# Patch embedding and first norm inside the block of all stages of a two-layer transformer kernel

**Profiler page.** How to read it: one execution, slowest core, us unless ns; L and a number is a source line. 1 busy time by engine, 2 the same in 40 slices (tenths; PEclk the granted TensorE clock), 3 DMA queues, 4 the chain that set the end, 5 groups by cost and what they waited for, 6 DMA issues and landing times.

```text
span 1167.3 us, 33992 instructions
## 1 busy us (share of the span) xinstructions
PE 1107.0 (95%) x13103; PEld 917.9 (79%) x13103; DVE 718.9 (62%) x2223; ACT 757.9 (65%) x3351; POOL 568.9 (49%) x858
## 2 busy tenths in 40 slices
PE   5689998899999999989999999999999999999898
PEld 4569887777777556448999999999899899898677
DVE  8435655666766304357877777877777777776201
ACT  1145554777777534528888887887788888787321
POOL 2124675554454685427655446555456555546200
PEclk9869998999999999999999999999999999999999
DMA  8133002100000000000000000000000000000000
GB/s 261 30 61 70 1 2 51 33 1 2 2 2 2 1 1 1 1 22 28 3 3 3 3 3 2 3 3 3 2 3 3 3 3 3 3 2 3 1 31 31
DMA packets 34737, 19.86 MB, mean 17 GB/s; under 512 B 24593, under 2 KB 32017, under 8 KB 34577
## 3 DMA queue, kind: packets, MB, share of 16 engines
q1 hardware_dynamic: 34432, 17.20, 5.5%
q10 hardware_dynamic: 144, 0.49, 0.1%
HBM read 15.12 MB, written 1.77 MB: 14 GB/s over the span
## 4 chain that ended last, share of the span: by engine, by line
PE 83%; DVE 5%; ACT 3%; issue 1%; POOL 0%; DVEq 0%; ACTq 0%; POOLq 0%
PE banks L1762 8%; PE banks L1814 7%; PE banks L1774 7%; PE banks L1830 5%; PE banks L1542 5%; PE banks L1802 4%; PE banks L1849 4%; PE banks L2213 3%; PE banks L2170 3%; PE banks L1807 3%; PE banks L1202 2%; PE banks L1239 2%; PE banks L1854 2%; PE banks L1260 2%; PE banks L1015 2%; PE banks L1790 2%
## 5 line engine op out<-in xcount | busy, mean ns | idle before, releaser
L2137 POOL TENSOR_TENSOR e_W<-e_W,e_RS 128x384 f32<-128x384 f32 x256 | 205.1, 827 | 263.1 <-DVE e_RS L2018 263.1
L1954 ACT ACTIVATE e_W<-banks,e_MX 128x128 f32<-128x128 f32 x768 | 268.9, 389 | 16.6 <-DVE e_MX L2006 15.1
L1954 ACT ACTIVATION_READ_ACCUMULATOR e_W<-banks,e_MX 128x1 f32 x768 | 176.2, 229 | 0.0
L1948 ACT COPY e_PT<-banks 128x512 f32<-128x512 f32 x128 | 70.0, 588 | 75.0 <-PE banks L1814 74.7
L1814 PE MATMUL banks<-ident,e_W 128*128 128x128 f32 x768 | 108.1, 275 | 2.6 <-POOL e_W L2137 1.4
L1762 PE MATMUL banks<-XT,e_wqk 128*128 128x141 f32 x768 | 106.4, 288 | 2.0 <-ACT e_K L1943 1.8
L1516 POOL TENSOR_TENSOR f_W<-f_W,e_RS 128x423 f32<-128x423 f32 x64 | 56.3, 891 | 93.3 <-DVE e_RST L1495 83.0
L1762 PEld LDWEIGHTS banks<-XT,e_wqk 128*128 128x128 f32 x768 | 96.1, 190 | 4.3 <-issue 2.5
L1774 PE MATMUL banks<-e_wv,XT 128*128 128x192 f32 (+1 forms) x512 | 95.1, 329 | 0.0
L1814 PEld LDWEIGHTS banks<-ident,e_W 128*128 128x128 f32 x768 | 87.0, 143 | 6.4 <-DVE e_ON L2043 3.2
L2006 DVE TENSOR_REDUCE e_MX<-banks 128x3 f32<-128x384 f32 x128 | 65.4, 552 | 41.3 <-PE banks L1802 41.3
(11 more groups left out here) (323 smaller groups left out, 2735.6 us busy)
## 6 DMA issues: line engine op xcount, KB each, us to landing
xp<-in_patches_dram SPq DMA_DIRECT2D x4, 768.0 KB, 8.9
H<-in_h_dram SPq DMA_DIRECT2D x1, 1728.0 KB, 11.1
out_dram<-H SPq DMA_DIRECT2D x6, 288.0 KB, 2.3
m_hid<-in_e_gu_dram SPq DMA_DIRECT2D x1, 1536.0 KB, 8.8
m_hid<-in_e_o_dram SPq DMA_DIRECT2D x4, 192.0 KB, 6.1
e_wqk<-in_e_qk_dram SPq DMA_DIRECT2D x8, 96.0 KB, 2.6
e_wqk<-in_e_qk_dram SPq DMA_DIRECT2D x24, 32.0 KB, 2.3
e_wv<-in_e_v_dram SPq DMA_DIRECT2D x4, 192.0 KB, 2.7
```

The lines of the kernel that those rows point to most:

```text
L1948: nc.scalar.copy(PT[:, 4 * u:4 * u + 4, :], bank[4 + u][:, 0:4 * P]).then_inc(s_pa, 1)
L1954: ex = nc.scalar.activation(W[n % 2][:, t, :], bank[i][:, x * P:(x + 1) * P], ACT.Exp, bias=MX[:, t:t + 1], accum_out=SM[n % 2][:, t:t + 1])
L2137: nc.gpsimd.tensor_tensor(x, x, RS[n % 2][:, 3 * i:3 * i + 3].unsqueeze(2).broadcast_to([P, 3, P]), ALU.mult).then_inc(s_nm, 1)
```

**Timings so far.**

| | before |
|---|---|
| median of 3 runs | 1170.02 us |
| the profiled execution's own time | 1169.02 us |
| its span | 1167.3 us |
| TensorE matmuls busy | 1107.0 us (95%) |
| VectorE / ScalarE / GpSimd busy | 718.9 / 757.9 / 568.9 us |
| chain that ended last, on TensorE | 83% |

**Task.**

```python
p = x.reshape(B, C, h, PATCH, w, PATCH).transpose(0, 2, 4, 3, 5, 1).reshape(B, h * w, 768)
y = jnp.einsum('bnd,de->bne', _layernorm(p, ln1_g, ln1_b), W_proj)      # embedding: norm, 768 -> 192,
patches = _layernorm(y, ln2_g, ln2_b)                                   # norm
x = jnp.concatenate([patches, txt], ...)                                # 16 x 141 x 192
...
# layer 0, attention, on the normed tokens; the kernel folds W_q W_k, W_v W_proj and W_q W_gp beforehand
qkv = x @ W_qkv + b_qkv
q, k, v = jnp.split(qkv, 3, axis=-1)
attn = softmax(jnp.einsum('bnd,bmd->bnm', q, k) * scale)
gw = softmax(q @ W_gp)
weights = attn * (a + (1.0 - a) * jnp.einsum('bng,bmg->bnm', gw, gw))
out = jnp.einsum('bnm,bmd->bnd', weights, v) @ W_proj + b_proj
...
# then: attention and feed-forward part of layer 0, four experts of windowed attention in layer 1,
# and its feed-forward part 192 -> 768 -> 192 with GELU and a residual
```

**Modification.** The embedding's and the first norm's code moves into the block of all stages, and the two ends of phase (with their barriers) go. The weights of the first attention (`a_wqkv`, `a_wproj`, `a_wgp`) are loaded right after the patches, ahead of the text rows of `H`; TensorE turns them ahead of the first embedding transpose and folds them ahead of the first embedding matmul, with other banks. The first norm goes by four groups, one for each pair of embedding tiles (0 to 3, 4 to 8, 9 to 12, 13 to 17). Tiles 0 to 8 are transposed around the last embedding matmuls, and tiles 9 to 17 during samples 1 to 7 of the first attention. In the last part the turn of the last two tiles goes behind the second half of the first `up`, and their forward transposes one group later. The many semaphores of the norms become nine shared ones (most of the diff's lines; left out here).

```diff
         a_wqkv, a_wproj, a_wgp = esb("a0_wqkv", [P, 2, 3 * C]), esb("a0_wproj", [P, 2, C]), esb("a0_wgp", [P, 2, GP])
+        a_qt, a_kt, a_vt = esb("a0_wqT", [P, 2, C + 1]), esb("a0_wkT", [P, 2, C + 1]), esb("a0_wvT", [P, 2, C + 1])
...
                     sp.dma_start(xp[:, 2 * q:2 * q + 2, :],
                                  d["patches"].rearrange("(t p) n -> p t n", p=P)[:, 2 * q:2 * q + 2, :]
                                  ).then_inc(s_p[q], 16)
+                for dst, src in ((a_wqkv, "a0_qkv"), (a_wproj, "a0_proj"), (a_wgp, "a0_gp")):
+                    sp.dma_start(dst[:, :, :], d[src]).then_inc(w_a0, 16)
...
-        end_phase()
...
-        def residual_norm(src, finish, save, twice, affine, beside=None, twin=False):
...
-            end_phase()
...
+        RING = 5
+        xn1 = [tsb(f"n1_xn{i}", [P, C]) for i in range(RING)]
         tok.close()
+        s_x1, s_f1, s_e1 = phase_sem(["norm1_normed", "norm1_transposed", "norm1_evacuated"])
+        G1 = [range(9 * q // 2, 9 * (q + 1) // 2) for q in range(PAIRS)]
+        forward1_at = {1: (9, 10), 2: (11, 12), 3: (13,), 4: (14,), 5: (15,), 6: (16,), 7: (17,)}
+
+        def first_stats(dve, q):
+            dve.wait_ge(s_hd[q], PLACED[q])
+            for i in G1[q]:
+                nc.vector.bn_stats(stats[:, i, :], H[:, i, :]).then_inc(s_nst, 1)
+            for i in G1[q]:
+                dve.wait_ge(s_nst, i + 1)
+                nc.vector.bn_aggr(mv[:, i, :], stats[:, i, :]).then_inc(s_nmv, 1)
...
+        def first_norm(dve, tiles):
+            dve.wait_ge(s_npw, next(g for g in G1 if tiles[-1] in g)[-1] + 1)
+            for i in tiles:
+                if i >= RING:
+                    dve.wait_ge(s_f1, i - RING + 1)
+                nc.vector.tensor_scalar(xn1[i % RING][:, :], H[:, i, :], mv[:, i, 0:1], rstd[:, i:i + 1], ALU.subtract,
+                                        ALU.mult).then_inc(s_x1, 1)
+
+        def first_forward(pe, dst, i):
+            pe.wait_ge(s_x1, i + 1)
+            nc.tensor.transpose(dst[:, 0:P], xn1[i % RING][:, 0:P], ident[:, :])
+            nc.tensor.transpose(dst[0:C1, P:2 * P], xn1[i % RING][:, P:C], ident[:, :]).then_inc(s_f1, 1)
+
+        def first_evacuate(act, src, i, last):
+            act.wait_ge(s_f1, last + 1)
+            nc.scalar.copy(XT[:, 0, i * P:(i + 1) * P], src[:, 0:P])
+            nc.scalar.copy(XT[0:C1, 1, i * P:(i + 1) * P], src[0:C1, P:2 * P]).then_inc(s_e1, 1)
...
         def load_late(sp):
+            sp.wait_ge(s_e1, TILES)
             load_up(sp, m_w1, d["f_w1"], w_ffn)
...
             with nc.Block() as block:
...
+                    for q in range(1, PAIRS):              # VectorE
+                        norm_embedded(q)
+                        first_stats(dve, q - 1)
+                        if q < PAIRS - 1:
+                            first_norm(dve, G1[q - 1])
...
+                    mm.then_inc(st_bd, 1)                  # TensorE
+                    fold_a0_turn(pe)
+                    pe.wait_ge(st_fm, PK)
+                    pe.wait_ge(st_one, 1)
+                    transpose(0)
+                    for t in range(PT_TILES):
+                        if t + 1 < PT_TILES:
+                            transpose(t + 1)
+                        if t == 0:
+                            fold_a0_products(pe)
+                        elif t == 2:
+                            pe.wait_ge(s_ae, 6)
+                        elif t == PT_TILES - 1:
+                            for i in G1[0]:
+                                first_forward(pe, FIRST_AT[i], i)
+                        embed(t)
+                    pe.wait_ge(st_yo, PT_TILES - 2)
+                    for i in G1[1]:
+                        first_forward(pe, FIRST_AT[i], i)
...
+                    fold_a0_turned(act)                    # ScalarE
+                    for t in range(PT_TILES):
+                        if t == 2:
+                            fold_a0_evacuate(act)
+                        act.wait_ge(st_tr, t + 1)
...
+                    for g in G1[0:2]:
+                        for i in g:
+                            first_evacuate(act, FIRST_AT[i], i, g[-1])
...
                     pe.wait_ge(sa_set, 3)                  # TensorE, first attention
+                    pe.wait_ge(s_ae, 6)
+                    pe.wait_ge(s_e1, G1[1][-1] + 1)
+                    pe.wait_ge(st_yo, PT_TILES)
                     map_keys(0)
...
                         transpose_weights(n)
+                        if n in forward1_at:
+                            for k, i in enumerate(forward1_at[n]):
+                                first_forward(pe, B_GP[:, (1 - k) * 2 * P:(2 - k) * 2 * P], i)
...
                             finish(n - 1)                  # VectorE
+                        if n + 1 in forward1_at:
+                            first_norm(dve, forward1_at[n + 1])
+                        if n == 1:
+                            first_stats(dve, PAIRS - 1)
...
                             up_part(g, m, 0, 0, P, True, False)      # TensorE, last part
-                        if g == 0:
-                            back_rest()
-                        if g == 1:
+                        if g == 2:
                             forward_rest()
                         for m in range(HM):
                             up_part(g, m, 1, m % 2 * C1, C1, False, True).then_inc(s_up, 1)
+                        if g == 0:
+                            back_rest()
...
                             else:                                    # in down
-                                pe.wait_ge(s_xe, TILES - 2 + 2 * t)
+                                pe.wait_ge(s_nra, T5 + TILES)
+                                pe.wait_ge(s_gc, B)
+                            if g == 1 and j < 2:
+                                pe.wait_ge(s_nev, T5 + TILES)
...
-                        if g == 0:                                   # ScalarE
-                            act.wait_ge(s_ft, TILES)
+                        if g == 1:
+                            act.wait_ge(s_nft, T5 + TILES)
                             for k, i in enumerate((TILES - 3,) + REST):
```

More of the change, by code:

```diff
@@ L151, in fusion_kernel @@
         s_w, = phase_sem(["tok_weights"])
+        N1, N2, N3, N4, N5 = (k * TILES for k in range(5))
+        T2, T3, T5 = (k * TILES for k in range(3))
+        s_nst, s_nmv, s_nve, s_npw = (sem(f"norm_{x}") for x in ("stats", "meanvar", "variance", "pow"))
+        s_nbt, s_nra, s_nxn, s_nft, s_nev = (sem(f"norm_{x}") for x in (
+            "back_transposed", "residual_added", "normed", "transposed", "evacuated"))
         s_aug = sem("padding_zeroed")
@@ L543, in fusion_kernel, with tsb @@
-        a_qt, a_kt, a_vt = esb("a0_wqT", [P, 2, C + 1]), esb("a0_wkT", [P, 2, C + 1]), esb("a0_wvT", [P, 2, C + 1])
-        a_g, a_vp, a_gq = esb("a0_G", [P, 2, C + 1]), esb("a0_VP", [P, 2, C]), esb("a0_GQ", [P, 2, GP])
+        def tsb(name, shape):
+            return tok.enter_context(nc.sbuf_tensor(name, shape, F32))
+        tokws = tsb("tokws", [P, PK, C])
+        bnp = tsb("bnp", [P, PT_TILES, 12])
+        mvp = tsb("mvp", [P, PT_TILES, 2])
+        ve = tsb("ve", [P, PT_TILES])
+        rp = tsb("rp", [P, PT_TILES])
@@ new lines, in fusion_kernel @@
+        bny = tsb("bny", [P, PT_TILES, 6])
+        mvy = tsb("mvy", [P, PT_TILES, 2])
+        vy = tsb("vy", [P, PT_TILES])
+        ry = tsb("ry", [P, PT_TILES])
+        xpt = [tsb(f"xpt{i}", [P, PK, P]) for i in range(2)]
+        xpn = [tsb(f"xpn{i}", [P, PD]) for i in range(4)]
+        brow = tsb("brow", [1, C])
+        one1 = tsb("one1", [1, P])
+        Y = tsb("Y", [P, PT_TILES, C])
+        (st_h, st_bn, st_mv, st_ve, st_rp, st_fm, st_bd, st_bc, st_nrm, st_tr, st_ev, st_mm, st_ybn, st_ymv, st_yve, st_ry,
+         st_yg, st_yo, st_one) = phase_sem([
+            "text_loaded", "patch_stats", "patch_meanvar", "patch_variance", "patch_rstd",
+            "tok_scaled", "bias_product", "bias_row", "patch_normed", "patch_transposed", "patch_evacuated",
+            "embedded", "embed_stats", "embed_meanvar", "embed_variance", "embed_rstd", "embed_scaled",
+            "embed_done", "tok_ones"])
@@ new lines, in fusion_kernel, with patch_rows @@
+        s_hd = phase_sem([f"embed_placed{q}" for q in range(PAIRS)])
+        def patch_rows(sample):
+            done = 0
+            while done < NPATCH:
+                p0 = (sample * SLOT + done) % P
+                n = min(NPATCH - done, P - p0)
+                yield p0, (sample * SLOT + done) // P, sample % 2 * NPATCH + done, n
+                done += n
+        PLACED = [16 * sum(len(list(patch_rows(4 * q + k))) for k in range(4)) for q in range(PAIRS)]
+        RING = 5
+        xn1 = [tsb(f"n1_xn{i}", [P, C]) for i in range(RING)]
@@ new lines, in first_pow @@
+        def first_pow(pool, q):
+            r = slice(G1[q][0], G1[q][-1] + 1)
+            pool.wait_ge(s_nve, G1[q][-1] + 1)
```

(162 more changed lines are left out.)

512 lines of the change are left out of this document (121 added, 391 removed).

**Outcome.** Faster: a run takes 1.2% less time than it did.

The changed kernel takes 1156.65 us (median of 4 runs, 1153.0 to 1159.25) against 1169.85 us before: a ratio of 0.9882, 95% interval 0.9845 to 0.9918. It is 13.2 us faster, where 20.5 were forecast. The profiled execution took 1159.25 us, its span is 1157.5 us, so it belongs to the slower of the four.

What follows compares the result with a forecast made beforehand. The prediction took the kernel's head to be bound by a chain through two barriers, not by TensorE's work. Its terms, -19.9 + 2 - 1 - 1.6 = -20.5 us, gave 1149.5 us, range 1143 to 1156.

Steps and rivals of the forecast that it cites:

- the empty stretch behind the embedding: Between last embedding matmul and first attention: 34.4 us taken away, about 5.5 us of norm, statistics and buffer setting left.
- the fold of the attention's weights: Moved ahead of the embedding matmuls: 14.1 us at half clock should be about 7 at full clock, 8 allowed.
- the first attention: In the first attention: nine tiles transposed there cost about 2 us, a first sample at full clock returns 1.
- tiles 0 to 3: Around the embedding matmuls: transposing these four tiles adds about 1 us.
- The nine tiles transposed in it: During the first attention, which TensorE fills: transposing nine tiles there gives back about 2 us.
- The first sample: At the start of the first attention: a first sample at the full clock returns 1 us.
- The last part: At the kernel's end: the 2.1 us wait for GpSimd goes, perhaps 0.5 us comes new, 1.6 us gained.
- a way to a slower kernel: Embedding and first samples: low clock costs 13 us, weight loads some 6, norms stretch seven samples; about 1172.5 us, chance 0.03.

**Why the prediction was right in direction and wrong in size.**

The prediction said faster, by 20.5 us (1149.5 us, range 1143 to 1156). Measured were 1156.65 us, 13.2 faster and 0.65 us above the range; the same kernel in a second set of runs had a median of 1154.13 us, within it. The mechanism was right: the kernel is faster because the empty stretch behind the embedding went. One large term of the sum was mis-sized: the fold of the attention's weights (they are turned, then multiplied together), moved ahead of the embedding, did not run at full clock there and cost 13.6 us in the first profile instead of the 8 allowed (12.1 by leaving it out). A smaller one, the first attention, was mis-sized by 3 us.

**The empty stretch: right.** Before, 34.4 us lay between the last embedding matmul (44.3 us) and the first attention (78.7 us), with two barriers, the fold and the norm of all tiles in it. The prediction left 5.5 us of it; 5.3 remain, which are the last tiles' norm, the statistics of four tiles and the setting of buffers on VectorE. This is why the kernel is faster at all.

**The fold ahead of the embedding: the step that failed.** The prediction said that the fold's 14.1 us at half clock would be about 7 us at full clock, allowed 8, and with 1 us for tiles 0 to 3 let the embedding end 9 us later. It ends 15.9 us later in the first profile of the changed kernel: 4.7 for the turning, 8.9 for the products, 0.4 because the weights land at 16.0 us and the patches' transposes could start at 15.7, about 1.0 for a slower first embedding tile (4.21 us against 3.19 before), 0.9 for tiles 0 to 3. What was wrong in the step is the clock. TensorE worked without a gap from 20 to 36 us, and the granted clock was at 0.50, the 1.2 GHz level, until the first embedding tile was through. That the embedding had run at 1.00 at that time was taken as a property of the place, and the fold did not inherit it.

How long the fold takes at full clock can be read from parts of it that ran at 1.00. The turning did with the fold moved behind four embedding tiles (first two lines). Sixteen of the 24 instructions of the products did in a second execution of the changed kernel (next three lines; below them the same sixteen at 0.50, in the first profile):

```profile
33.38 2.66 PE L326 MATMUL banks<-ident,a_wqkv 128*128 128x128 f32 x12 [0.78 <-DVE Y L800]
35.97 0.58 PE L331 MATMUL banks<-ident,rows 1*128 1x1 f32 x4
```

```profile
24.73 1.01 PE L339 MATMUL banks<-a_wkT,a_wqT 128*65 128x193 f32 x4
25.67 1.26 PE L345 MATMUL banks<-a_wgp,a_wqT 128*128 128x49 f32 x8
26.86 1.11 PE L351 MATMUL banks<-a_wproj,a_wvT 128*128 128x192 f32 x4
```

```profile
25.08 1.74 PE L339 MATMUL banks<-a_wkT,a_wqT 128*65 128x193 f32 x4
26.74 2.02 PE L345 MATMUL banks<-a_wgp,a_wqT 128*128 128x49 f32 x8
28.69 1.94 PE L351 MATMUL banks<-a_wproj,a_wvT 128*128 128x192 f32 x4
```

The turning took 36.55 - 33.38 = 3.2 us instead of 4.7, and the sixteen took 27.97 - 24.73 = 3.2 us instead of 30.63 - 25.08 = 5.6. An estimate from this for all products is 8.9 x 3.24 / 5.55 = 5.2 us, and for the fold 8.4 us. So the 8 us allowed were nearly right for a full clock. Of the 5.6 us paid above them, about 5.2 are the clock, and 0.4 that the fold does not quite halve.

Why the clock was low was followed up in four kernels. With TensorE kept busy ahead of the fold, the turning ran at 0.95 and the products at 0.51 all the same, and the kernel took 1154.47 us, no less. With the fold moved behind four embedding tiles, where the clock was at 1.00, the products ran at 0.53 and two embedding tiles behind them were slow too; that kernel took 1156.85 us. With dense transposes in the products' place there, the clock fell already in the turning, but came back while the transposes ran, and the kernel took 1153.87 us. In a second execution of the changed kernel, unaltered, the clock was at 1.00 from 24.7 to 28 us, and fell to 0.50 while TensorE worked on products alone, without a gap. So the products lose the clock, and what ran before them does not carry it. The turning, or the 0.8 us of empty TensorE ahead of it, can lose it as well. What keeps it down for up to 9 us behind the products stays open.

That this term is the main cause of the missing gain is shown by leaving the fold out (GpSimd fills its results with other values): that kernel took 1142.0 us, 12.1 us less than the changed kernel beside it at 1154.13, and its attention started at 51.4 us, against 65.5 and 61.7 in the two profiles of the changed kernel. The 12.1 us are 4.1 more than the 8 allowed, and 1154.13 misses the forecast by 4.6. How much of the miss it is depends on the execution: by the spans the first profile misses 10.7 us of the gain, 6.7 of them at the start of the first attention (65.5 against the 58.8 us forecast), and the second misses 5.8 us, 2.9 of them there.

**The attention: 1 us expected, 4.0 measured.** From the first to the last mapping of keys, the first attention takes 167.9 - 65.5 = 102.4 us instead of 177.1 - 78.7 = 98.4. The nine tiles transposed in it cost 2.0 us (two transposes of 0.11 us each in the chain), as forecast. The first sample was to return 1 us by a full clock; it costs 1 us instead: TensorE is empty for 4.1 us before it, and the clock falls once more (0.69 on average from 61 to 72 us). The chain of waits of the kernel after shows 0.8 of the last 1 us, in the third sample:

```profile
82.43 0.58 DVE n_xn L299 x2
83.01 1.31 DVE stats L281 x5
84.32 0.35 DVE mv L284 x5
...
84.94 0.36 DVE a_sneg L1097
...
85.32 0.82 ACT a_ES L1044 x4
86.14 0.17 ACT a_GT L1047
...
86.45 0.67 PE banks L959 x4
```

The statistics of the last five tiles (L281, L284) stand on VectorE ahead of the maximum for the softmax (L1097), and the exponentials and TensorE (L959) wait for it: 0.8 us of empty TensorE. The prediction counted this work on TensorE alone and not in VectorE's order.

**The last part: right.** 1.6 us were forecast for the turn of the last two tiles behind the second half of the first `up`. The kernel after gains 1.7 us from there on (from 8.4 to 10.1 us ahead of the kernel before), and the wait that comes new is 0.2 us instead of the 0.5 allowed.

The terms add up to -34.4 + 5.3 + 15.9 + 4.0 - 1.7 = -10.9 us; the spans of the two profiles differ by 9.8 us. Of the 1.1 us between them 0.9 arise in the stages between, and the rest behind the last matmul; they were not followed up. The prediction also named a way to a slower kernel: the low clock moves into the embedding and the first samples, for 26 us that cost 13, the weight loads hold up the first stage by 6, and the added norms stretch seven samples by half a us each (22.5 us in sum, so 1172.0 and not the 1172.5 us given). Its first part did come to pass in the first profile, from 16 to 36 us and once more in the first sample. It cost about 5.2 us in the fold, 1.0 in the first embedding tile and 1 in the first sample; the weight loads cost 0.4 us, and the added norms 0.8 us in one sample.

**What to carry to other kernels.**

Work that is moved from a phase at half clock into a busy one does not inherit the busy one's clock: look at what the moved instructions are, and price them at the length they had, or by a run, and count what stands behind them as slow too. A removed barrier is worth what ran between its two sides only where that work does not come back ahead of the same chain; here 29.1 us went and 15.9 came back. Moved work belongs into the order of each engine that does it: five statistics on VectorE, ahead of a maximum on which all wait, cost TensorE 0.8 us.

**What the runs showed of the hardware that was not expected.**

A busy TensorE is not a full clock. In the changed kernel it was busy in 11.00 of 11 us from 25 to 36 us at a granted clock of 0.50, on products of 193, 49 and 192 columns with 128, 65 and 64 rows and on the first embedding tile behind them, while in another kernel 42 transposes of 128 rows and columns brought the clock back within 6.3 us. In a second execution of the changed kernel the clock fell from 1.00 to 0.50 at 28 us, amid such products and with no empty time. The Trainium skill ("TensorE: Matmul & The Clock Gate", section "What's actually happening") says that activity releases the throttle. In these runs a TensorE without a gap went with either level.

Not all work follows the clock alike. From 1.00 to 0.50 an embedding tile goes from 2.12 to 4.21 us (a ratio of 2.0), sixteen of the products from 3.2 to 5.6 us (1.7), and the turning from 3.2 to 4.7 us (1.5).

The clock's row is not to be trusted at the very start. In the kernel before it shows 1.00 from 10 to 20 us, but the twelve transposes at 15.67 us took 2.79 us, while six took 0.88 us later. In the second execution of the changed kernel it shows 1.00 from 20 to 24 us, where twelve transposes took 2.82 us. The length of a known instruction is the better clock there.
